# When the contexts of a second attention are loaded, and how queries are spread for the first

## The chip, the cores and the metric

The kernel runs on one core of one Trainium2 chip. The metric is the device time of one execution in microseconds; lower is better. Times are given for timed runs and for one execution taken with the hardware profiler.

## What is computed

One layer of a decoder on x (32 batches of 56 tokens, width 128) with a context of 1500 tokens per batch. Three blocks follow each other, each with a residual and a layer norm:

```python
x = _layernorm(x + attn(x))        # 16 heads of width 8, causal, with a reflection recurrence, gates
x = _layernorm(x + xattn(x, ctx))  # one head: softmax(q k^T) v over 1500 context tokens per batch
x = _layernorm(x + ffn(x))         # a further self attention, then 8 experts, the top 2 weighted
```

The attention over the context has keys and values that are linear in the context:

```python
q = query @ Wq.T + bq; k = key @ Wk.T + bk; v = value @ Wv.T + bv
w = softmax(q @ k.T * scale)
return w @ v
```

The first attention's logits of a query at t come from keys and queries that earlier tokens have reflected. Within chunks of 8 tokens they are made step by step; between chunks by products of the chunk's transformed queries and keys.

## The kernel before, in words

All work is in one program with one written-out stream of instructions per engine, tied by semaphores. Nothing is scheduled by a compiler: each engine does its instructions in the order of the code, and a wait holds all that stands behind it on that engine. Tokens are handled in 16 tiles of two batches (112 tokens), heads times width on the partitions. The 32 batches also fall into two halves of 16, half 0 and half 1.

*First attention.* Reflection rounds (`products`, `reflect` on VectorE, `reduce_U` and `reduce_S` on TensorE) run over both halves. The products between chunks are "far units": 22 per half (`far` on TensorE, L1537; 64 small matmuls each), in an order of chunks c = 1 to 6, first two units with spread queries, then two with transformed keys. "Spread" means that each query value is written to four slots, masked by quads of partitions, so that one matmul serves four heads (`spread_queries`; on ScalarE for half 0, on VectorE for half 1, L1088). Half 0's far units run among half 1's rounds; half 1's begin when the rounds are over. Then the loop `body_a` goes over tiles i = 0 to 15, with a skew of up to five tiles between steps. TensorE turns the probabilities (L1619), makes the output product of tile i - 2 (L1628), the second attention's queries of tile i - 5 (L1633), the value product of tile i - 1 (L1647), and turns the normed tile i - 4 (L1660). VectorE scales probabilities (L1132), norms (L1145 to L1155), and in tiles 1 to 7 makes the softmax of half 1; GpSimd makes the root for the norm (L556, L558), which VectorE's L1145 waits for. Six remaining steps of far units of half 1 are spread over the first six tiles.

*Second attention.* `body_b` goes over tiles. VectorE turns both batches of the next tile's context (`turn`, L1116), then takes the maximum of the scores (L1205); TensorE makes scores (`scores_b`, L1572, closed by `beyond_b`, L1578, which counts b_sc), turned probabilities (L1679) and value products (L1690, counts b_pv). Contexts are used as they are, with the weights folded into the queries (`xwqk`).

*SyncE's queue.* All loads are issued by SyncE on one queue, in the order of its code. `context(i, u)` loads tile i's context, 1344 KB and 156 KB, and for the first five tiles 36 KB more, into slot i % 5 of `ctxr`. `keep_queries(h)` copies half h of the queries to DRAM (`qkeep`), once `b_qxe` counts 8 tiles of queries, and `queries(i)` reads tile i's queries back in another layout into one of two buffers of `qtr` (four DMAs of 56 KB); from tile 2 on it first waits until the scores of tile i - 1 are made. The slots of `ctxr` lie in one memory region with arrays of the first attention: slots 0 to 3 with those that are done when the last far unit and the last decay have been added; slot 4 with `pa` and `paT`, the probabilities of the first attention. The semaphore `a_pv` counts the first attention's value products, `a_wo` its output products.

TensorE's own instructions also reach it by DMA, in blocks of 16 KB on a queue that the profile calls q8 instruction.

Of the kernel before, what the change touches and what calls it, by code (L numbers as in the profile page):

```python
# [8 lines left out]
ALU = mybir.AluOpType  # L9
# [10 lines left out]
T8 = 8  # L20
NK = NS // T8
GB = NB // CH
HB = NB // 2
# [4 lines left out]
SLOTS = 5  # L28
# [7 lines left out]
NU = 4 * (NK - 2) + 2  # L36
# [64 lines left out]
def far_unit(u):  # L101

    return u // 4 + 1, u // 2 % 2 == 1, u % 2
# [41 lines left out]
def build(nc, a, out):  # L145

    ctx = ExitStack()
    with ctx:
        def sb(name, shape, dtype=F32):
            return ctx.enter_context(nc.sbuf_tensor(name, shape, dtype))  # L150
# [13 lines left out]
        quad_mask = sb("quad_mask", [128, 4])  # L164
# [107 lines left out]
        vq = [qx[:, h * HB * (NK - 1) * T8:(h + 1) * HB * (NK - 1) * T8].rearrange("p (b c t) -> p b c t", c=NK - 1, t=T8) for h in range(2)]  # L272
# [79 lines left out]
        def _(sp):  # L352
# [23 lines left out]
            def context(i, u):  # L376
                sp.dma_start(ctxr[0:CE, u], ctx_v[i][0:CE]).then_inc(b_ctx[u], 16)
                sp.dma_start(ctxr[CE:CR, u], ctx_v[i][CE:CR]).then_inc(b_ctx[u], 16)
                if i < SLOTS:
                    sp.dma_start(ctxr[CR:128, u], ctx_v[i][0:128 - CR]).then_inc(b_ctx[u], 16)  # L380

            def keep_queries(h):
                sp.wait_ge(b_qxe, NT // 2 * (h + 1))
                ts = slice(h * (NTOK // 2), (h + 1) * (NTOK // 2))
                for k in range(4):
                    sp.dma_start(qkeep[:, k, ts], qx[JL * k:JL * k + JL, ts]).then_inc(b_qk[h], 16)

            def queries(i):
                sp.wait_ge(b_qk[2 * i // NT], 64)
                if i >= 2:  # L390
                    sp.wait_ge(b_sc, i - 1)
                for g in range(4):
                    sp.dma_start(qtr[JL * g:JL * g + JL, i % 2], qkeep[:, :, i * TP:(i + 1) * TP]).then_inc(b_qte[i % 2], 16)

            for i in range(NT):
                if i == SLOTS - 1:
                    keep_queries(0)
                    queries(0)
                    queries(1)
                    sp.wait_ge(a_pv, NT)  # L400
                    sp.wait_ge(a_wo, NT)
                if i == SLOTS:
                    queries(2)
                    keep_queries(1)
                if i >= SLOTS:
                    queries(i - 2)
                    sp.wait_ge(b_pv, i - SLOTS + 1)
                context(i, i % SLOTS)
# [574 lines left out]
        def _(dve):  # L983
# [100 lines left out]
            def spread_queries(lo, hi):  # L1084

                dve.wait_ge(s_K, 2 * NR)
                dve.wait_ge(s_far, 10 if hi == 4 else NU)
                dve.tensor_tensor(qxp[:, :, lo - 1:hi - 1].rearrange("p b c t x -> p b (c t) x"),  # L1088
                                  vq[1][:, :, lo - 1:hi - 1, :].rearrange("p b c t -> p b (c t)").unsqueeze(3).broadcast_to([128, HB, 3 * T8, 4]),
                                  quad_mask[:, :].unsqueeze(1).unsqueeze(1).broadcast_to([128, HB, 3 * T8, 4]), ALU.mult).then_inc(s_qb, 1)  # L1090

            products(0)
            products(1)
# [10 lines left out]
                    sums(0, m // 2 - 5)  # L1104
            reflect(2 * NR - 2)
            reflect(2 * NR - 1)
            spread_queries(1, 4)
            spread_queries(4, NK)

            def turn(i, b):  # L1110
# [299 lines left out]
        def _(pe):  # L1410
# [98 lines left out]
            def far(half, u):  # L1509

                c, keys, q = far_unit(u)
                W, bank, done = T8 * c, far_bank(half, u), NU * half + u
                if u == 0:
                    pe.wait_ge(s_K, NR * half + NR - 4)
                    if half == 0:
                        pe.wait_ge(s_prep_ev, 5)
                    else:
                        pe.wait_ge(s_prep_ev, NPREP)
                        pe.wait_ge(s_X, 2 * NR)
                        pe.wait_ge(s_fe, NU)  # L1520
                elif u >= (2 if half == 0 else 4):
                    pe.wait_ge(s_fe, done - 1)
                if keys:
                    pe.wait_ge(s_ex, (NK - 2) * half + c)
                    x = exp_slots[((NK - 2) * half + c - 1) % 4].rearrange("p b x t -> p b (x t)")
                else:
                    if half == 0:
                        pe.wait_ge(s_qx, 1 if c < 3 else 2)
                    else:
                        pe.wait_ge(s_qb, 1 if c < 4 else 2)  # L1530
                    x = qxp[:, :, c - 1].rearrange("p b t x -> p b (t x)")
                K = tok(kT)
                for i in range(HB // 2):
                    b = half * HB + q * (HB // 2) + i
                    for g in range(4):
                        rs = slice(32 * g, 32 * g + 32)
                        mm = pe.matmul(ps[rs, bank, i * W:(i + 1) * W], x[rs, q * (HB // 2) + i, :], K[rs, b, 0:W],  # L1537
                                       start=True, stop=True, tile_position=(32 * g, 32 * g))
                mm.then_inc(s_far, 1)
# [430 lines left out]
```

## Time and profile before

| | |
|---|---|
| median of 3 timed runs | 713.05 us (712.94 to 717.41) |
| the profiled execution, its own time | 711.43 us |
| span of its instructions | 709.6 us |
| mean granted TensorE clock | 0.925 |
| TensorE, matmuls | 615.0 us busy, 87% |
| VectorE | 441.3 us, 62% |
| ScalarE | 296.3 us, 42% |
| GpSimd | 175.2 us, 25% |
| moved by DMA | 44.82 MB, of it 43.56 MB on SyncE's queue |

The profiled execution lies 1.6 us below the median of the timed ones, and 1.8 us of it lie around the span. Busy shares are means over stages of different kind; the reflection rounds, the first attention's tiles (about 170 to 275 us), the second attention (to about 420 us), the third and the experts each have their own limit. A granted clock of 1.00 is TensorE's full 2.4 GHz, 0.50 its lower level of 1.2 GHz.

### The profile page before, as it was taken

The numbers are of one execution on the slowest core, as the hardware profiler recorded it, in microseconds if no ns is written. First come the engines' busy times: TensorE is split into PE (matmuls) and PEld (weight loads), VectorE is DVE, ScalarE is ACT, GpSimd is POOL, SyncE is SP. The second block draws the span as 40 slices with busy tenths as digits, with TensorE's granted clock in tenths as the row PEclk, the third lists the DMA queues.
The fourth block names the chain that finished last, engine by engine and source line by source line (L and its number), as shares of the span: only waits on it lengthen the run. The fifth ranks groups of instructions, "written<-read, shape, count | busy, mean of one in ns | idle before, by whom it ended". The sixth has DMA issues, their size and how long they took to land.

```text
span 709.6 us, 20838 instructions
## 1 busy us (share of the span) xinstructions
PE 615.0 (87%) x8906; PEld 420.7 (59%) x8906; DVE 441.3 (62%) x827; ACT 296.3 (42%) x596; POOL 175.2 (25%) x330
## 2 busy tenths in 40 slices
PE   5978679785876687999999979888899999999994
PEld 2544346544765574666666667666665666776672
DVE  1688878999266676777777559999733322322244
ACT  3831072223443352444444444544534444444441
POOL 7112222233124451122212431333420100000043
PEclk9999786997567698999999999999989999999998
DMA  4000000000003945798875200000003122211101
GB/s 96 0 1 1 0 3 4 5 1 2 5 4 90 215 108 133 176 208 203 202 189 142 75 2 2 3 2 0 2 1 136 67 81 82 80 22 61 68 14 39
DMA packets 27801, 44.82 MB, mean 63 GB/s; under 512 B 12491, under 2 KB 21373, under 8 KB 27715
## 3 DMA queue, kind: packets, MB, share of 16 engines
q1 hardware_dynamic: 27715, 43.56, 24.3%
q8 instruction: 68, 1.11, 0.7%
q14 instruction: 18, 0.15, 0.1%
HBM read 41.66 MB, written 1.89 MB: 61 GB/s over the span
## 4 chain that ended last, share of the span: by engine, by line
PE 54%; DVE 26%; ACT 8%; issue 8%; POOL 2%; DMA 1%; DVEq 0%; ACTq 0%; POOLq 0%
PE ps L1760 13%; PE ps L1747 11%; PE ps L1572 7%; DVE small L1205 4%; PE ps L1537 4%; ACT R L889 3%; PE ps L1487 2%; PE ps L1619 2%; DVE R L1049 2%; DVE R L1038 2%; DVE R L1053 2%; DVE R L1287 2%; PE ps L1647 2%; PE ps L1423 1%; DVE small L1282 1%
## 5 line engine op out<-in xcount | busy, mean ns | idle before, releaser
L914 ACT ACTIVATE hid<-ps,b1e 128x448 f32<-128x448 f32 x128 | 75.9, 633 | 89.0 <-PE ps L1747 81.0
L1760 PE MATMUL ps<-hid,w2r 128*128 128x448 f32 x256 | 102.3, 543 | 0.8 <-DVE qx L1383 0.8
L1374 DVE TENSOR_TENSOR R<-ps,R 128x448 f32<-128x448 f32 x32 | 20.0, 625 | 107.5 <-PE ps L1760 100.2
L1760 PEld LDWEIGHTS ps<-hid,w2r 128*128 128x128 f32 x256 | 48.5, 191 | 40.3 <-issue 39.5
L1572 PE MATMUL ps<-R,qtr 32*56 32x384 f32 x1024 | 58.1, 514 | 6.1 <-ACT R L889 5.6
L1747 PE MATMUL ps<-xh,w1h 128*128 128x448 f32 x128 | 57.7, 451 | 0.0
L1116 DVE STREAM_TRANSPOSE R<-R 128x1536 f32<-128x1536 f32 x32 | 55.0, 1754 | 0.1
L1487 PE MATMUL ps<-R,blockones 128*128 128x512 f32 (+9 forms) x108 | 40.8, 497 | 8.3 <-DVE R L1038 8.3
L1747 PE MATMUL ps<-xh,w1l 128*128 128x448 f32 x128 | 47.6, 372 | 0.0
L1747 PE MATMUL ps<-xl,w1h 128*128 128x448 f32 x128 | 47.3, 370 | 0.0
L1690 PE MATMUL ps<-R 125*56 125x128 f32 x768 | 45.3, 274 | 0.0
L527 POOL TENSOR_TENSOR early<-R 128x112 f32<-128x112 f32 (+7 forms) x16 | 25.3, 1583 | 78.9 <-DVE R L1053 57.9
L1690 PEld LDWEIGHTS ps<-R 125*56 125x56 f32 x768 | 41.4, 130 | 2.5 <-issue 2.5
L623 POOL TENSOR_TENSOR w1l<-w1r,R 128x512 fp32r<-128x512 f32 x8 | 10.2, 1273 | 122.4 <-DVE R L1227 106.6
L1205 DVE TENSOR_REDUCE small<-ps 120x1 f32<-120x1536 f32 x16 | 28.1, 1755 | 18.4 <-PE ps L1578 18.4
L854 ACT COPY R<-ps 125x480 f32<-125x480 f32 x48 | 25.2, 560 | 24.1 <-PE ps L1679 24.1
L1487 PEld LDWEIGHTS ps<-R,blockones 128*128 128x128 f32 x108 | 20.0, 207 | 25.7 <-issue 13.0
L773 ACT COPY R<-ps 128x64 f32<-128x64 f32 (+5 forms) x44 | 14.6, 333 | 48.8 <-PE ps L1537 48.7
L1537 PE MATMUL ps<-R 32*32 32x8 f32 (+5 forms) x1536 | 22.8, 206 | 11.8 <-issue 8.2
L1537 PEld LDWEIGHTS ps<-R 32*32 32x32 f32 x1536 | 20.0, 126 | 17.8 <-issue 16.9
L538 POOL TENSOR_TENSOR R<-R 128x128 f32<-128x128 f32 (+6 forms) x14 | 19.8, 1415 | 40.9 <-ACT R L773 40.9
L889 ACT ACTIVATE R<-ps,small 120x1536 f32<-120x1536 f32 x16 | 24.7, 1541 | 12.5 <-DVE small L1214 12.5
(281 smaller groups left out, 1279.9 us busy)
## 6 DMA issues: line engine op xcount, KB each, us to landing
R<-in_ctx SPq DMA_DIRECT2D x16, 1344.0 KB
R<-ewk SPq DMA_DIRECT2D x8, 896.0 KB, 5.6
qtr<-qkeep SPq DMA_DIRECT2D x64, 56.0 KB
R<-in_ctx SPq DMA_DIRECT2D x16, 156.0 KB
w1r<-in_L_ffn_W SPq DMA_DIRECT2D x8, 256.0 KB, 5.5
w2r<-in_L_ffn_W SPq DMA_DIRECT2D x8, 256.0 KB, 2.9
res<-in_x SPq DMA_DIRECT2D x1, 896.0 KB, 6.8
qkeep<-qx SPq DMA_DIRECT2D x8, 112.0 KB, 2.0
```

The source lines that it names most:

```text
L527: nc.gpsimd.tensor_tensor(o, groups(kT, half)[:, :, 0:t + 1], groups(qT, half)[:, :, t:t + 1].broadcast_to([128, HB * NK, t + 1]), ALU.mul ...
L854: nc.scalar.copy(pxT[0:CR, j % 2, r * 4 * QP:(r + 1) * 4 * QP], ps[0:CR, 4 + (3 * j + r) % 2, 0:4 * QP])\
L889: nc.scalar.activation(px[0:QP, i % 2].rearrange("p c (g n) -> p g c n", n=JL), ps[0:QP, 0:4, 0:SW].rearrange("p g (c n) -> p g c n", n=JL ...
L914: nc.scalar.activation(hid[:, n % 2, f, :], ps[:, 1 + f, 0:CW], ACT.Relu, bias=b1e[:, e % 2, f:f + 1]).then_inc(m_relu, 1)
L1116: dve.transpose(cT[:, i % 2, b].rearrange("p c k n -> p (c k n)"), ctxr[:, i % SLOTS, b, :]).then_inc(b_tr, 1)
L1205: dve.tensor_reduce(stat(i, MX, 1, QP), ps[0:QP, 0:4, 0:SW], AX.XY, ALU.max).then_inc(b_mx, 1)
L1487: mm = pe.matmul(ps[:, 2 * (n % 2) + lo // 512, 0:hi - lo], blockones[:, :], T_of[kind][:, lo:hi], start=True, stop=True)
L1537: mm = pe.matmul(ps[rs, bank, i * W:(i + 1) * W], x[rs, q * (HB // 2) + i, :], K[rs, b, 0:W], start=True, stop=True, tile_position=(32 * g ...
L1572: pe.matmul(ps[64 * b:64 * b + NS, g, 0:SW], qtr[rs, w, k, b * NS:(b + 1) * NS], cT[rs, w, b, :, k, :], start=(k == 0), stop=(k == 3 and g ...
L1690: mm = pe.matmul(ps[64 * b:64 * b + NS, 7, 0:D], pxT[0:CR, j % 2, c * QP + 64 * b:c * QP + 64 * b + NS], ctxr[0:CR, j % SLOTS, b, c * D:(c ...
L1747: mm = pe.matmul(ps[:, 1 + f, 0:CW], w[:, e % 2, f * 128:(f + 1) * 128], x[:, c * CW:(c + 1) * CW], start=(part == 0), stop=(part == 2))
L1760: mm = pe.matmul(ps[:, out_bank(n), 0:CW], w2r[:, e % 2, f, :], hid[:, n % 2, f, :], start=(f == 0), stop=(f == FC - 1))
```

## The change

Three edits. In SyncE's order, the copy of half 0's queries, the loads of queries 0 and 1, and the wait for the last value product (`a_pv`) now stand behind context 0 and ahead of contexts 1 to 3; the wait for the last output product (`a_wo`) stays ahead of context 4. VectorE's spread of half 1's queries is made for chunk 1, for chunks 2 and 3, and for chunks 4 to 6 in three instructions in place of two, and the count of far units of half 0 for which each waits is lower. TensorE's far units wait for the matching count of `s_qb`.

```diff
             for i in range(NT):
-                if i == SLOTS - 1:
+                if i == 1:
                     keep_queries(0)
                     queries(0)
                     queries(1)
                     sp.wait_ge(a_pv, NT)
+                if i == SLOTS - 1:
                     sp.wait_ge(a_wo, NT)
                 if i == SLOTS:
                     queries(2)
@@
             def spread_queries(lo, hi):
                 dve.wait_ge(s_K, 2 * NR)
-                dve.wait_ge(s_far, 10 if hi == 4 else NU)
+                dve.wait_ge(s_far, min(NU, 4 * hi - 6))
                 dve.tensor_tensor(qxp[:, :, lo - 1:hi - 1].rearrange("p b c t x -> p b (c t) x"),
-                                  vq[1][...].unsqueeze(3).broadcast_to([128, HB, 3 * T8, 4]),
-                                  quad_mask[:, :]....broadcast_to([128, HB, 3 * T8, 4]), ALU.mult).then_inc(s_qb, 1)
+                                  vq[1][...].unsqueeze(3).broadcast_to([128, HB, (hi - lo) * T8, 4]),
+                                  quad_mask[:, :]....broadcast_to([128, HB, (hi - lo) * T8, 4]), ALU.mult).then_inc(s_qb, 1)
@@
-            spread_queries(1, 4)
+            spread_queries(1, 2)
+            spread_queries(2, 4)
             spread_queries(4, NK)
@@
-                        pe.wait_ge(s_qb, 1 if c < 4 else 2)
+                        pe.wait_ge(s_qb, (1, 2, 2, 3, 3, 3)[c - 1])
```

On SyncE before, from inside context 3 on (R is the region of `ctxr`; three DMAs per context, and in brackets what an instruction waits for):

```order
L378 DMA R<-in_ctx 13x2x1536
L380 DMA R<-in_ctx 3x2x1536
L386 DMA qkeep<-qx 32x896 [waits b_qxe]
L386 DMA qkeep<-qx 32x896 x3
L393 DMA qtr<-qkeep 32x4x112 [waits b_qk0]
L393 DMA qtr<-qkeep 32x4x112 x3
L393 DMA qtr<-qkeep 32x4x112 [waits b_qk0]
L393 DMA qtr<-qkeep 32x4x112 x3
L377 DMA R<-in_ctx 112x2x1536 [waits a_wo,a_pv]
L378 DMA R<-in_ctx 13x2x1536
L380 DMA R<-in_ctx 3x2x1536
L393 DMA qtr<-qkeep 32x4x112 [waits b_sc,b_qk0]
```

On SyncE after the change, from the last DMA of context 0 on:

```order
L380 DMA R<-in_ctx 3x2x1536
L386 DMA qkeep<-qx 32x896 [waits b_qxe]
L386 DMA qkeep<-qx 32x896 x3
L393 DMA qtr<-qkeep 32x4x112 [waits b_qk0]
L393 DMA qtr<-qkeep 32x4x112 x3
L393 DMA qtr<-qkeep 32x4x112 [waits b_qk0]
L393 DMA qtr<-qkeep 32x4x112 x3
L377 DMA R<-in_ctx 112x2x1536 [waits a_pv]
L378 DMA R<-in_ctx 13x2x1536
L380 DMA R<-in_ctx 3x2x1536
L377 DMA R<-in_ctx 112x2x1536
```

The copies to `qkeep` and the loads of queries 0 and 1 have moved ahead of contexts 1, 2 and 3, and so has the wait for `a_pv`; context 4, with its wait for `a_wo`, and then queries 2 follow as before.

On VectorE before, from the last reflection to the first tile's probabilities:

```order
L1049 TENSOR_TENSOR R<-ps,R 128x768 [waits s_U]
L1053 TENSOR_TENSOR qx<-qx,R 128x768 [waits s_X]
L1088 TENSOR_TENSOR R<-qx,quad_mask 128x16x96 [waits s_far,s_K] x2
L1132 TENSOR_TENSOR R<-R,rinv 128x14x56 [waits s_rinv]
L1132 TENSOR_TENSOR R<-R,rinv 128x14x56
```

And after:

```order
L1050 TENSOR_TENSOR R<-ps,R 128x768 [waits s_U]
L1054 TENSOR_TENSOR qx<-qx,R 128x768 [waits s_X]
L1089 TENSOR_TENSOR R<-qx,quad_mask 128x16x32 [waits s_far,s_K]
L1089 TENSOR_TENSOR R<-qx,quad_mask 128x16x64 [waits s_far,s_K]
L1089 TENSOR_TENSOR R<-qx,quad_mask 128x16x96 [waits s_far,s_K]
L1134 TENSOR_TENSOR R<-R,rinv 128x14x56 [waits s_rinv]
L1134 TENSOR_TENSOR R<-R,rinv 128x14x56
```

The rows' last number is queries times four slots: one spread of 96 is now one of 32 and one of 64, and that of 96 behind it stays; all stand where the two stood.

## Rows read from the trace of the kernel before

**Rows 1.** The page, part 4: the chain that ended last, by engine.

```profile
PE 54%; DVE 26%; ACT 8%; issue 8%; POOL 2%; DMA 1%; DVEq 0%; ACTq 0%; POOLq 0%
```

**Rows 2.** Windows: stretch, length, engines' busy (instructions), PEclk, DMA share, GB/s.

```profile
170.00:222.00 52.00, 39.92 (x1787) 34.43 (x1788) 25.08 (x51) 20.15 (x55) 16.38 (x22) 0.64 0.02 5
...
224.00:256.00 32.00, 22.37 (x526) 18.75 (x527) 21.88 (x51) 12.51 (x28) 12.62 (x29) 0.73 0.87 199
...
254.00:256.00 2.00, 1.68 (x70) 1.34 (x69) 1.71 (x5) 1.41 (x3) 1.03 (x3) 1.00 0.11 37
...
274.00:276.00 2.00, 0.54 (x6) 0.36 (x6) 1.97 (x4) 0.35 (x1) 0.00 (x0) 0.87 0.86 122
...
276.00:280.00 4.00, 3.40 (x50) 2.15 (x51) 2.70 (x5) 1.63 (x2) 0.00 (x0) 0.50 0.47 114
...
290.00:322.00 32.00, 30.84 (x490) 20.59 (x484) 24.28 (x42) 14.29 (x28) 6.96 (x19) 1.00 0.95 210
```

**Rows 3.** Instruction queue: transfers, MB, share; 170 to 222, then 226 to 240.

```profile
q8 instruction: 14, 0.23, 1.9%
...
q8 instruction: 1, 0.02, 0.6%
```

**Rows 4.** TensorE's timeline: start, us, line, operation, [idle before <- releaser].

```profile
170.69 1.89 PE L1537 MATMUL ps<-R 32*32 32x8 f32 x128 [3.50 <-DVE R L1088]
...
244.76 0.60 PE L1647 MATMUL ps<-R,early 56*32 56x56 f32 x21 [4.20 <-issue]
...
245.53 1.70 PE L1619 MATMUL ps<-ident,R 128*120 128x128 f32 x7
...
258.33 0.93 PE L1619 MATMUL ps<-ident,R 128*120 128x128 f32 x7
...
260.77 0.93 PE L1619 MATMUL ps<-ident,R 128*120 128x128 f32 x7
...
264.48 1.06 PE L1647 MATMUL ps<-R,early 56*32 56x56 f32 x64
```

**Rows 5.** Timeline of VectorE in the first attention.

```profile
168.79 3.52 DVE L1088 TENSOR_TENSOR R<-qx,quad_mask 128x1536 f32<-128x1536 f32 x2
...
238.44 0.18 DVE L1155 BATCH_NORM_AGGREGATE small<-small 112x2 f32<-112x6 f32 x1
...
240.27 0.47 DVE L1145 TENSOR_SCALAR stage<-stage,small 112x128 f32<-112x128 f32 x1 [0.71 <-POOL small L558]
...
241.37 0.18 DVE L1155 BATCH_NORM_AGGREGATE small<-small 112x2 f32<-112x6 f32 x1
...
261.27 0.18 DVE L1155 BATCH_NORM_AGGREGATE small<-small 112x2 f32<-112x6 f32 x1
```

**Rows 6.** Timeline of SyncE's DMA issues.

```profile
224.23 0.33 SPq L377 DMA_DIRECT2D R<-in_ctx  x1
...
255.21 1.73 SPq L386 DMA_DIRECT2D qkeep<-qx  x4
...
259.73 5.59 SPq L393 DMA_DIRECT2D qtr<-qkeep  x8
...
267.12 0.33 SPq L377 DMA_DIRECT2D R<-in_ctx  x1
...
271.44 2.47 SPq L393 DMA_DIRECT2D qtr<-qkeep  x4
```

**Rows 7.** Timeline of all engines at the second attention's start.

```profile
270.61 3.42 DVE L1116 STREAM_TRANSPOSE R<-R 128x1536 f32<-128x1536 f32 x2
...
278.12 1.57 PE L1572 MATMUL ps<-R,qtr 32*56 32x384 f32 x16 [0.60 <-ACT R L889]
...
283.44 0.25 PE L1578 MATMUL ps<-edge 1*56 1x36 f32 x4
...
287.90 0.90 PE L1572 MATMUL ps<-R,qtr 32*56 32x384 f32 x16 [0.48 <-DVE R L1116]
...
292.00 0.25 PE L1578 MATMUL ps<-edge 1*56 1x36 f32 x4
```

More of the change, by code:

```diff
@@ L1086, in spread_queries @@
                 dve.wait_ge(s_K, 2 * NR)
-                dve.wait_ge(s_far, 10 if hi == 4 else NU)
+                dve.wait_ge(s_far, min(NU, 4 * hi - 6))
                 dve.tensor_tensor(qxp[:, :, lo - 1:hi - 1].rearrange("p b c t x -> p b (c t) x"),
-                                  vq[1][:, :, lo - 1:hi - 1, :].rearrange("p b c t -> p b (c t)").unsqueeze(3).broadcast_to([128, HB, 3 * T8, 4]),
-                                  quad_mask[:, :].unsqueeze(1).unsqueeze(1).broadcast_to([128, HB, 3 * T8, 4]), ALU.mult).then_inc(s_qb, 1)
+                                  vq[1][:, :, lo - 1:hi - 1, :].rearrange("p b c t -> p b (c t)").unsqueeze(3).broadcast_to([128, HB, (hi - lo) * T8, 4]),
+                                  quad_mask[:, :].unsqueeze(1).unsqueeze(1).broadcast_to([128, HB, (hi - lo) * T8, 4]), ALU.mult).then_inc(s_qb, 1)
             products(0)
```

## The prediction

> **What bounds the kernel now.** I read four views in this order. The chain that ended last [rows 1] is over half TensorE with VectorE second: no engine is the bound throughout, so each stage has to be read by itself. The windows [rows 2] come next. From 170 to 222 us, the first attention's far products, TensorE works through 1787 matmuls with the DMA engines almost idle (share 0.02); from 224 to 256 us, most of the same attention's second half, it does 526 while the DMA share is 0.87: contexts 0 to 3 are arriving. Then the instruction queue [rows 3]: 14 transfers of 16 KB in the first stretch, so one for every 1787 / 14 = 128 matmuls and about 52 / 14 = 3.7 us apart; TensorE's program is fetched by the same DMA engines. From 226 to 240 us one is served. Last the timelines. TensorE halts inside a run of value products with no semaphore to wait for, 4.20 us "issue" before 244.76 [rows 4], and restarts slowly: the probabilities' transposes take 1.70 us there and 0.93 us later. I read this stop as a fetch that stands behind context data. What runs behind it is the second attention, whose tiles then follow each other in 8.9 us, and each tile needs two transfers: its context (for VectorE's turn and the value product) and its queries (for the scores).
>
> **The change, part by part.**
>
> *Queries spread in three instructions.* TensorE sat idle 3.50 us for the first of the two spreads, which take 3.52 us together, 1.76 each, for 1536 elements [rows 4, 5]. The first is now 512 elements: 1.76 / 3 = 0.6 us; half of it, 0.9, is the upper end, if much of an instruction's time is fixed. TensorE starts 1.76 - 0.6 = 1.15 us earlier (0.9 at the upper end). The second spread (1024 elements, 1.2 us) is first needed by the fifth far unit, several us later, and the third later still; the one added instruction costs VectorE some 0.05 us ahead of work that nobody waits for. The lower waits on s_far cost and gain nothing, as all 22 units of half 0 were counted before VectorE reached the spread. The shift carries: between 170 and 222 us TensorE is the late engine. Gain 1.15 us.
>
> *Contexts 1 to 3 leave the first attention.* Only context 0 is loaded there. The 4.20 us stop and the slow restart should go. What is late next is not TensorE: VectorE's statistics and GpSimd's root take turns, and VectorE's aggregate of one tile follows that of the tile before by 241.37 - 238.44 = 2.93 us, with a wait for GpSimd in it [rows 5], in a place with no stop. From 241.37 to 261.27 five tiles took 19.90 us; at 2.93 they take 14.65. Gain 5.25 us. Ends: nothing, if the stop has another cause; and 19.90 - 5 x 2.44 = 7.7 us, if TensorE's own distance (258.33 to 260.77 [rows 4]) should rule. The aggregate's is the nearer, since this loop is the slower of the two and was not under a stop where I read it. Together with the spread the last value product, which ended at 264.48 + 1.06 = 265.5, ends at 265.5 - 6.4 = **259.1**.
>
> *The queue behind it.* SyncE's order is now context 0, the copies of the queries to DRAM, queries 0 and 1, a wait for the last value product, contexts 1, 2, 3, a wait for the last output product (1.5 us later, hidden: the three issues take as long), context 4, queries 2. The copies and queries 0 and 1 took from 255.21 to 259.73 + 5.59 = 265.3 [rows 6]; their condition, the first half's queries, comes in tile 12, about 8 us earlier than before, so SyncE is free at some 257 and is not late for 259.1. Queries 0 arrive well before the first scores.
>
> How long do four contexts take? Before, contexts 0 to 3 were issued from 224.23 on [rows 6], and the last bytes moved in the window 254 to 256, at 37 GB/s [rows 2]: 31.8 us. Contexts 1 to 4 are the same twelve DMAs. Context 4 is therefore in at 259.1 + 31.8 = 290.9. That alone would do, as VectorE turns it a tile later. But queries 2 stand behind it. They are issued after the first scores (about 265) and go through the same queue; before, they were issued at 271.44, 4.3 us behind context 4, and at 274 to 276 the queue was still moving small pieces at 122 GB/s with a share of 0.86 [rows 2, 6]. Their 224 KB at that rate are 1.8 us; part of it fills engines that the last pieces of a context leave free, so I add 1.4: **292.3**. Tile 2's scores need them, and began at 287.90 [rows 7]. Late by 4.4 us.
>
> The Trainium skill's page "DMA: Bandwidth & Descriptors" (section "Queues, rings and completion order") says that each DMA engine takes the descriptors of one ring in order; by that rule queries 2 cannot pass, as I have assumed.
>
> Is anything else later? Context 1 takes between 7 us (its share of the batch, 31.8 / 4 = 8, less the tail) and 10 us (context 4 alone, issued 267.12, with the queue busy until 276 [rows 2, 6]). VectorE would turn it at 270.61 - 6.4 = 264.2 [rows 7] and gets it at 269, late by 5 us; tile 1's scores move from 278.12 - 6.4 to about 276.7 and end at 282.3, long before 292.3. So this delay is swallowed by the one for queries 2, and not added. Contexts 2 and 3, at intervals of 8 us, come within 1 us of their turn.
>
> *The clock.* TensorE now idles from about 286 to 292. Before, an idle time ahead of tile 1 (274.4 to 278.1, broken by a short piece of work) left it at a granted clock of 0.50 from 276 to 280, its lower level of 1.2 GHz [rows 2], and tile 1's scores took 283.44 + 0.25 - 278.12 = 5.6 us against 292.00 + 0.25 - 287.90 = 4.35 us of tile 2 [rows 7]. That slow piece falls now on tile 2: 1.2 us more.
>
> **Sum.** 4.4 + 1.2 = **+5.6 us**. Against the profiled execution of 711.43 us this is 717.0; the median of the three timed runs is 713.05, 1.6 above it, and on that scale the time is **718.7**. A measurement of this kernel tells about 1% (7.1 us) from no change. From tile 3 on nothing moves further: queries 3 are behind the second copy, 2.5 us after queries 2, and are needed 9.8 us after them; contexts 5 on are issued as tiles are finished. The MoE's weights keep their distance.
>
> **Rivals.**
>
> *The batch or its order is kinder.* If queries 2 were not held by context 4, the contexts bind: scores of tile 1 at 276.7, those of tile 2 some 9.8 us after (278.12 to 287.90 [rows 7]), 286.5: -1.4 us, 711.7. For it: contexts alone moved faster than in a batch. Against it: one queue, and small pieces seen only behind the context. Chance 0.12. That all loads hide and the 6.4 us stay (706.7) needs contexts 1 and 2 in 5 us and 10 us; 0.03.
>
> *The stop stays (slower side).* If TensorE's 4.20 us is not the loads' doing, the value product ends at 265.5 - 1.15 = 264.4, queries 2 land at 297.6, and with 1.2 the sum is 297.6 - 287.9 + 1.2 = +10.9, 724.0. It decides as soon as less than 4 of the 5.25 us come. Against: one transfer served in 14 us beside one in 3.7 [rows 3]. Chance 0.08.
>
> Here the Trainium skill speaks against this change: "Runtime: NRT & Kernel Launch", section "Instruction fetch mechanics", has the sequencer fetch the next 16 KiB block while the present one runs, at a cost "mostly hidden". By that the stop would be something else and this rival would hold; the rows of the instruction queue have the blocks' size right and the hiding wrong where matmuls are this short.
>
> *Fetches behind a deep queue.* The same mechanism in the second attention: a tile there is about one block of instructions (490 matmuls in 32 us, 3.6 tiles, are 136 a tile [rows 2]), a tile lasts 8.9 us, and under load 14 us saw one block. If TensorE halts 1 us a tile for the first six tiles: +11.6, 724.7. Against: from 290 to 322 the DMA share is 0.95 already and TensorE is busy 30.84 of 32 us. Chance 0.12.
>
> **How the numbers follow.** Forecast 0.63 (own range +2.5 to +9: T between 257 and 261, the batch between 30 and 33 us, the clock's price 0 to 2), kinder 0.12, all hidden 0.03, stop stays 0.08, fetches 0.12, other 0.02. Slower by over 7.1 us: both slow rivals 0.20 and a sixth of the forecast, 0.10: 0.30. Faster by over 7.1 us: 0.02. Within: 0.68. The range reaches from the kinder rival, 711.5, to the slow ones, 725.
>
> **What the profile after would show.** The first spread 0.6 us and TensorE's wait some 2.3 us; no issue wait over 1 us after context 0 is in (about 234); the last value product near 259; VectorE idle about 5 us for context 1; TensorE idle 5 to 6 us before tile 2's scores, which wait for queries 2, with a clock of 0.50 behind it; 8.9 us per tile as before. Wrong if queries 2 land before context 4 is in, if tile 2's scores follow tile 1's at under 11 us, or if TensorE still halts for several us with only one context in the queue.

## The result and the profile after

The changed kernel takes **719.18 us** (median of 9 runs, 717.15 to 720.34), the kernel before, in the same sessions, 714.25 us (9 runs, 712.15 to 717.41). The ratio is 1.0057, interval [1.0037, 1.0077]: slower by 0.6%; the two medians are 4.9 us apart. (The ratios, here and below, are not the quotients of the two medians, which would be 1.0069 here; they differ from those by up to 0.3%.) That is inside the 1% that I had called the reach of a measurement; with nine runs on each side the sign can still be told.

The profiled execution took 719.03 us, its span is 717.2 us. Up to VectorE's first spread the programs are alike, and yet this stretch took 168.79 us in the one execution and 171.61 in the other: 2.8 us of plain scatter. So I count every time from the start of the first spread, which both programs make.

| from the start of the first spread, us | before | after | difference |
|---|---|---|---|
| TensorE starts the far products | 1.91 | 0.84 | -1.07 |
| last value product of the first attention ends | 96.75 | 90.33 | -6.42 |
| scores of tile 1 begin | 109.33 | 108.81 | -0.52 |
| scores of tile 2 begin | 119.11 | 125.18 | +6.07 |
| scores of tile 3 begin | 127.58 | 135.89 | +8.31 |
| scores of the last tile begin | 234.80 | 243.11 | +8.31 |
| from there to the end of the span | 306.05 | 302.51 | -3.54 |

The first step gains, the second attention's start loses more, the steady part keeps what it was given, and the rest, in which no code is changed, is shorter. The sum, -6.42 + 14.73 - 3.54, is +4.8.

The start of the far products (the first attention's products between chunks), in the timelines of VectorE and TensorE after:

```profile
171.61 3.59 DVE L1089 TENSOR_TENSOR R<-qx,quad_mask 128x512 f32<-128x512 f32 x3
...
172.44 1.74 PE L1539 MATMUL ps<-R 32*32 32x8 f32 x117 [2.44 <-DVE R L1089]
```

Three spreads take 3.59 us where two took 3.52, and TensorE's wait is 2.44 where it was 3.50 [rows 4, 5].

The stretch behind it, the far products, is not free of stops. TensorE's "issue" waits there in the kernel before, from 168 to 222 us (sum, times, longest):

```profile
PE ps L1537 <- issue: 9.3, 7, 2.0
```

In the changed kernel they are 9.6 us in 9. The DMA engines are all but idle there (share 0.02 [rows 2]), so TensorE can stop for a block of its program without any context on the move. The profile logs each transfer on q8, and in all twelve traces of this document every "issue" wait of TensorE of over 1 us between 165 and 270 us ends 1.2 to 1.6 us after a block has arrived, though blocks come no oftener than every 3.3 us or so. The 4.20 us stop of [rows 4] too: its block moves from 242.02 to 243.30, and TensorE goes on at 244.76. What the prediction took for a fetch is one.

Windows of the kernel after: stretch, length, busy of the engines (instructions), PEclk, DMA share, GB/s.

```profile
228.00:262.00 34.00, 30.62 (x822) 25.53 (x822) 27.29 (x61) 17.66 (x42) 20.32 (x42) 0.82 0.29 74
...
291.00:296.00 5.00, 0.00 (x0) 0.00 (x0) 0.88 (x2) 0.00 (x0) 0.00 (x0) 0.90 1.07 260
...
299.20:302.00 2.80, 2.80 (x28) 1.01 (x34) 0.20 (x1) 0.56 (x1) 0.00 (x0) 0.52 0.53 138
...
308.00:340.00 32.00, 30.84 (x481) 19.31 (x468) 23.92 (x39) 14.20 (x28) 6.54 (x18) 1.00 0.87 210
```

In the first attention's second half TensorE now does 822 matmuls in 34 us, against 526 in 32, with a DMA share of 0.29 against 0.87 [rows 2]. From 291 to 296 it does nothing while the DMA engines move 260 GB/s; behind that it runs at a granted clock of 0.52, its lower level of 1.2 GHz. From 308 on it is busy 30.84 of 32 us, exactly as before.

TensorE's waits from 222 to 262 us after: line <- releaser, sum, times, longest.

```profile
PE ps L1630 <- DVE stage L1152: 6.3, 6, 3.4
PE ps L1649 <- issue: 0.8, 1, 0.8
```

The 4.20 us of "issue" [rows 4] are gone, and in this stretch only 0.8 us are left; what is late is VectorE's normalisation, as expected of a loop whose late engine is no longer TensorE.

SyncE's issues after:

```profile
226.40 0.33 SPq L377 DMA_DIRECT2D R<-in_ctx  x1
...
250.07 1.73 SPq L386 DMA_DIRECT2D qkeep<-qx  x4
253.59 5.36 SPq L393 DMA_DIRECT2D qtr<-qkeep  x8
262.00 0.33 SPq L377 DMA_DIRECT2D R<-in_ctx  x1
...
267.85 5.81 SPq L393 DMA_DIRECT2D qtr<-qkeep  x4
273.70 8.93 SPq L386 DMA_DIRECT2D qkeep<-qx  x4
```

SyncE has queries 0 and 1 out by 258.95, waits for the last value product, and issues contexts 1 to 4 from 262.00 to 267.76. Queries 2 follow, and issuing itself is now slow: 5.81 us for four against 2.47 [rows 6], and 8.93 for the second copy against 1.73 for the first. The first two loads of queries 2 still go out in some 0.6 us each, the last two take 2.2 and 2.3: a queue that can hold no more would look like this, but how much it holds was not measured.

VectorE and TensorE after, around the end of the first attention and the first tiles of the second:

```profile
257.66 0.18 DVE L1157 BATCH_NORM_AGGREGATE small<-small 112x2 f32<-112x6 f32 x1
...
260.57 0.18 DVE L1157 BATCH_NORM_AGGREGATE small<-small 112x2 f32<-112x6 f32 x1
...
260.87 1.07 PE L1649 MATMUL ps<-R,early 56*32 56x56 f32 x64
...
272.89 3.44 DVE L1118 STREAM_TRANSPOSE R<-R 128x1536 f32<-128x1536 f32 x2 [5.82 <-DMA R<-in_ctx]
...
280.42 1.58 PE L1574 MATMUL ps<-R,qtr 32*56 32x384 f32 x16 [0.60 <-ACT R L890]
280.73 3.44 DVE L1118 STREAM_TRANSPOSE R<-R 128x1536 f32<-128x1536 f32 x2 [0.64 <-DMA R<-in_ctx]
...
285.83 0.25 PE L1580 MATMUL ps<-edge 1*56 1x36 f32 x4
...
296.79 1.57 PE L1574 MATMUL ps<-R,qtr 32*56 32x384 f32 x16 [6.98 <-DMA qtr<-qkeep]
...
303.11 0.25 PE L1580 MATMUL ps<-edge 1*56 1x36 f32 x4
...
307.50 0.90 PE L1574 MATMUL ps<-R,qtr 32*56 32x384 f32 x16 [0.41 <-ACT R L890]
```

They answer to [rows 5] and [rows 7]. VectorE waits 5.82 us for context 1, then 0.64 for context 2. TensorE waits 6.98 us for queries 2 ahead of tile 2's scores, and these take 303.36 - 296.79 = 6.57 us where they took 4.35. That is the loss.

The shorter rest, in windows of the stretch from 100 to 125 us behind the last tile's first scores. Before:

```profile
503.59:528.59 25.00, 22.70 (x270) 17.34 (x270) 12.07 (x42) 11.44 (x24) 6.73 (x16) 0.85 0.00 1
```

After:

```profile
514.72:539.72 25.00, 21.88 (x230) 16.54 (x220) 14.00 (x48) 12.96 (x29) 7.20 (x17) 1.00 0.01 2
```

The code is the same there; the granted clock is 0.85 in one execution and 1.00 in the other. In the profiles of nine of the experiments below (all but the loads alone, which had 303.19) this rest took, in rising order, 302.39, 302.47, 302.49, 302.80, 302.88, 303.11, 303.11, 305.24 and 305.92 us. The two long ones are the spread alone (305.92), which keeps the order of loads of the kernel before, and queries 2 behind two contexts (305.24). In these two the clock of the same 25 us is 0.86, in the loads alone and the other seven 0.96 to 1.00. So 3 us hang on whether the clock stays up in a stretch far behind the change. Whether that is chance, or comes from when the stretch begins, no run here tells.

### The profile page after: what moved, and what is told of

It is laid out like the page before. It is cut to its first block, busy times and chain, and to the rows that moved or that the text cites. A ratio compares the mean times of both kernels' runs of the same rounds, so it can differ in the third digit from the quotient of the medians.

```text
span 717.2 us, 20839 instructions
## 1 busy us (share of the span) xinstructions
PE 616.6 (86%) x8906; PEld 418.8 (58%) x8906; DVE 442.0 (62%) x828; ACT 296.9 (41%) x596; POOL 177.1 (25%) x330
## 4 chain that ended last, share of the span: by engine, by line
PE 51%; DVE 25%; ACT 8%; issue 7%; DMA 4%; POOL 3%; SPq 0%; DVEq 0%; ACTq 0%; POOLq 0%
PE ps L1762 13%; PE ps L1749 11%; PE ps L1574 7%; PE ps L1539 4%; DMA qtr<-qkeep 4%; DVE small L1207 3%; ACT R L890 3%; PE ps L1489 2%; DVE R L1050 2%; DVE R L1289 2%; DVE R L1039 2%; DVE R L1054 2%; PE ps L1425 2%; PE ps L1621 2%; DVE small L1284 1%
## 5 line engine op out<-in xcount | busy, mean ns | idle before, releaser
L1489 PE MATMUL ps<-R,blockones 128*128 128x512 f32 (+9 forms) x108 | 42.6, 515 | 6.6 <-DVE R L1039 6.6
L1574 PEld LDWEIGHTS ps<-R,qtr 32*56 32x56 f32 x1024 | 16.0, 129 | 24.4 <-issue 20.6
```

The costliest lines, as they stand in the source:

```text
L1489: mm = pe.matmul(ps[:, 2 * (n % 2) + lo // 512, 0:hi - lo], blockones[:, :], T_of[kind][:, lo:hi], start=True, stop=True)
L1574: pe.matmul(ps[64 * b:64 * b + NS, g, 0:SW], qtr[rs, w, k, b * NS:(b + 1) * NS], cT[rs, w, b, :, k, :], start=(k == 0), stop=(k == 3 and g ...
```

## The experiments

All times are compared with the kernel before; a cut of code is against the changed kernel unless another is named. "vp" stands for the end of the first attention's last value product, counted from the first spread (before 96.75, after 90.33).

### The two halves of the change apart

**The spread alone** (the kernel before, with VectorE's and TensorE's part of the change):

```diff
-            spread_queries(1, 4)
+            spread_queries(1, 2)
+            spread_queries(2, 4)
```

> The kernel before with the spread of half 1's queries in three instructions alone; the loads stay as they were. Theory (the forecast's): TensorE's wait for the first spread falls from 3.5 to about 2.4 us and the time by 1.1 us (0.15%), while the 4 us stop of TensorE at about 240 us stays. Rival 1 (the shift is eaten by the next fetch of instructions): the wait falls and the last value product stands where it was, 0 us. Rival 2 (the spread carries the gain of the first attention): the last value product comes 5 us or more earlier.

Measured: 712.02 against 714.83 us, ratio 0.9968 [0.9935, 1.0001]. TensorE starts 1.07 us earlier, but vp is 96.77, what it was. TensorE's stops in its timeline:

```profile
247.78 0.59 PE L1648 MATMUL ps<-R,early 56*32 56x56 f32 x21 [4.22 <-issue]
...
255.37 0.88 PE L1648 MATMUL ps<-R,early 56*32 56x56 f32 x49 [1.60 <-issue]
```

In this profile the gain at the start was gone before any context was on the move. In the run of value products that TensorE begins at 220.02 in the kernel before, the lead is 51.23 - (223.06 - 172.03) = 0.2 us. It was lost in the stops of the far products, which scatter: with the spread in three instructions ten profiles reach this place 49.07 to 51.48 us after the first spread (mean 50.1), with two instructions two profiles reach it at 51.23 and 52.43, and the code up to there is the same within each group. So the spread seems to be worth its microsecond on average and is lost in the scatter of a single profile. The ratio leaves room for anything from nothing to 4.6 us.

**The loads alone** (the kernel before, with SyncE's order of the change):

```diff
-                if i == SLOTS - 1:
+                if i == 1:
                     keep_queries(0)
                     queries(0)
                     queries(1)
                     sp.wait_ge(a_pv, NT)
+                if i == SLOTS - 1:
                     sp.wait_ge(a_wo, NT)
```

> The kernel before with SyncE's new order alone; the spread stays in two instructions. Theory: from the first spread's start to the last value product's end 96.75 - 5.3 = 91.4 us, no issue wait of TensorE over 1 us there; then contexts 1 to 4 and queries 2 in a row, tile 2's scores about 35 us after context 1 is issued, at half the clock; in all about 6 us slower than before, some 1 us slower than with both parts. Rival (the loads have nothing to do with the stop): about 96 us to the last value product and 11 us slower than before.

Measured: 719.1 against 714.83 us, ratio 1.0075 [1.0042, 1.0108]. The whole change is in here. No "issue" wait of 1 us or more is left behind 222 us, and vp is 92.96, 3.8 us earlier and not the 5.25 of my term. The place where the rest is lost lies ahead of the loads, in the kernel before and in this one:

```profile
220.02 0.60 PE L1647 MATMUL ps<-R,early 56*32 56x56 f32 x29 [0.50 <-issue]
...
221.21 0.61 PE L1648 MATMUL ps<-R,early 56*32 56x56 f32 x29 [0.50 <-issue]
```

From the first spread to here it is 51.23 us before and 52.43 in this run, with the same code and idle DMA engines; from here to vp it is 45.52 us before and 40.53 in this run. The loads alone are thus worth 5.0 us in the stretch in which they were moved. The waits from 262 to 302 us:

```profile
PE ps L1573 <- DMA qtr<-qkeep: 8.1, 1, 8.1
DVE R L1117 <- DMA R<-in_ctx: 6.5, 3, 5.3
```

The two halves (0 and 3.8 at vp) add up to less than the whole (6.4). With the scatter of the far products, 2.4 us between profiles of the same code, single profiles can't tell whether anything is missing.

### What stops TensorE: how many contexts

**All four contexts early, each issued when the one before has landed**, with the spread of the change. It has the load of before without the depth of its queue.

```diff
             for i in range(NT):
-                if i == 1:
+                if 1 <= i < SLOTS - 1:
+                    sp.wait_ge(b_ctx[i - 1], 48)
+                if i == SLOTS - 1:
                     keep_queries(0)
                     queries(0)
                     queries(1)
                     sp.wait_ge(a_pv, NT)
-                if i == SLOTS - 1:
                     sp.wait_ge(a_wo, NT)
```

> Contexts 0 to 3 all loaded early, as before the change, but each issued only when the one ahead of it has landed; the spread in three instructions. The same bytes pass in the first attention, the queue never holds more than one context. Theory A (a fetch of instructions waits for what is queued ahead of it): with one context queued it waits about 3 us as with two contexts early; no stop over 1.5 us at tile 9 or later, and from tile 9's transposes to the last value product's end 21.5 to 23 us. Theory B (it is enough that the DMA engines are busy): the 4 us stop comes back somewhere in tiles 9 to 15 and that stretch takes 25 us or more. Either way the loads last to about 260 us, so the first scores may wait 2 to 5 us for queries 0; in all 0 to 7 us faster than before under A, 0 to 4 slower under B.

Measured: 710.96 against 715.85 us, ratio 0.9963 [0.9932, 0.9994]; vp 98.40. TensorE's stops:

```profile
242.01 0.59 PE L1650 MATMUL ps<-R,early 56*32 56x56 f32 x21 [3.56 <-issue]
...
250.32 0.87 PE L1650 MATMUL ps<-R,early 56*32 56x56 f32 x49 [1.37 <-issue]
...
261.50 0.61 PE L1650 MATMUL ps<-R,early 56*32 56x56 f32 x28 [2.89 <-issue]
```

The stops are nearly as long with one context in the queue at a time. Depth is not what makes them; a context on the move is enough. The stops came back as under theory B, but the kernel is not slower, as B had it: in the profiles vp and the last tile's scores come 1.7 and 1.3 us later than before, and the rest is 2.9 us shorter, in the stretch whose clock no experiment explains.

**Three contexts early** (contexts 0 to 2, then queries 0 and 1, the wait, context 3, queries 2, context 4):

```diff
-                if i == 1:
+                if i == 3:
                     keep_queries(0)
                     queries(0)
                     queries(1)
                     sp.wait_ge(a_pv, NT)
                 if i == SLOTS - 1:
                     sp.wait_ge(a_wo, NT)
+                    queries(2)
                 if i == SLOTS:
-                    queries(2)
                     keep_queries(1)
```

> Contexts 0, 1 and 2 early and all at once, contexts 3 and 4 behind the last value product, queries 2 between them. Theory A: a queue of three contexts at the fetch near 235 us brings back a stop of 2 to 4 us, tile 9 to the last value product 24 to 26 us, 1 to 4 us slower than with two early. Theory B, the same sign; but if nothing comes back (21.5 to 22.5 us) then only the fourth context's load, or the place of the fetch in the batch, makes the stop, and the kernel is as fast as with two early.

Measured: 707.86 against 715.85 us, ratio 0.9914 [0.9882, 0.9946]; vp 94.87. One stop of the long kind is there:

```profile
243.87 0.59 PE L1649 MATMUL ps<-R,early 56*32 56x56 f32 x21 [5.05 <-issue]
```

**Two contexts early** (contexts 0 and 1, queries 0 and 1, the wait, context 2, then queries 2 and contexts 3 and 4):

```diff
-                if i == 1:
+                if i == 2:
                     keep_queries(0)
                     queries(0)
                     queries(1)
                     sp.wait_ge(a_pv, NT)
+                if i == 3:
+                    queries(2)
                 if i == SLOTS - 1:
                     sp.wait_ge(a_wo, NT)
                 if i == SLOTS:
-                    queries(2)
                     keep_queries(1)
```

> Contexts 0 and 1 loaded early, contexts 2 to 4 behind the last value product, queries 2 behind context 2. Theory (a fetch of TensorE's instructions stands behind context data, so the stop depends on how long the loads last): loads last to about 242 us; a stop of 0 to 3 us near 240 and none near 251, the first spread to the last value product 90 to 94 us; VectorE's wait for context 1 is gone; in all 4 to 8 us faster than before. Rival (any load there brings back the whole stop and its half clock): 96 us to the last value product, and no more than 2 us faster than before.

Measured: **704.72** against 714.83 us, ratio 0.9876 [0.9831, 0.992]: faster than both kernels. In the profiles, counted from the first spread, it is 9.2 us: 5.95 up to the last tile's scores, and 3.25 in the rest, which go with the clock there (0.97 against 0.85). vp is 89.18, no later than with one context early. TensorE's waits from 222 to 262 us, and behind them its only wait for queries up to 302 us, at tile 4:

```profile
PE ps L1631 <- DVE stage L1153: 6.8, 4, 3.6
PE ps L1663 <- issue: 0.7, 1, 0.7
...
300.60 0.90 PE L1575 MATMUL ps<-R,qtr 32*56 32x384 f32 x16 [0.50 <-DMA qtr<-qkeep]
```

So the number of early contexts has a step between two and three. The queues show the same, data (q1) and instruction (q8): packets, MB, share of the engines. Before, 226 to 244 us:

```profile
q1 hardware_dynamic: 756, 4.23, 100.5%
q8 instruction: 2, 0.03, 0.9%
```

Three early, the same stretch:

```profile
q1 hardware_dynamic: 733, 4.04, 98.6%
q8 instruction: 2, 0.03, 0.9%
```

Four early and paced:

```profile
q1 hardware_dynamic: 520, 2.80, 60.0%
q8 instruction: 2, 0.03, 1.0%
```

Two early:

```profile
q1 hardware_dynamic: 576, 3.15, 75.1%
q8 instruction: 3, 0.05, 1.4%
```

After the change (229 to 247 us):

```profile
q1 hardware_dynamic: 233, 1.24, 25.5%
q8 instruction: 3, 0.05, 1.4%
```

Where TensorE stopped, two blocks of its program arrived in these 18 us; where it did not, three. The paced kernel moved less data here than the one with two early and still got only two: the two early contexts (1.54 MB each) are all in by 244 us, and the four paced ones still coming. A count of two or three blocks is a small one, but the distance of the first two blocks behind 226 us says the same in all twelve traces: 9.5 to 10.0 us in the four kernels with three or four early contexts, which all have the long stop (9.73 before), and 5.0 to 6.1 us in the eight with one or two, which don't. The late block does not move slowly. Its transfer took 1.3 to 1.7 us in the four, 1.0 to 1.4 in the eight; it begins late.

### What holds tile 2: the place of queries 2

**Queries 2 behind context 1**, the second copy behind context 4:

```diff
                     sp.wait_ge(a_pv, NT)
+                if i == 2:
+                    queries(2)
                 if i == SLOTS - 1:
                     sp.wait_ge(a_wo, NT)
                 if i == SLOTS:
-                    queries(2)
                     keep_queries(1)
```

> The changed kernel with queries 2 issued behind context 1 and ahead of contexts 2 to 4, and the second copy of queries behind context 4 as before. Theory (queries 2 behind four contexts are what costs): TensorE no longer waits 7 us for queries before tile 2's scores; these start 9.5 to 10.5 us after tile 1's instead of 16.4, at or near the full clock, and the kernel is 7 to 9 us faster than the changed one, so 2 to 4 us faster than before; VectorE's wait of about 6 us for context 1 stays. Rival (the batch of contexts binds by itself): contexts 2 and 3 are now late for VectorE, pushed back by 2 us, the wait moves there, and the gain is under 3 us: still slower than before.

Measured: 712.57 against 714.83 us, ratio 0.9987 [0.9955, 1.0019]. The wait for queries 2 is gone, but another has come, and I had not expected it. SyncE's issues and the waits for contexts:

```profile
269.06 3.25 SPq L393 DMA_DIRECT2D qtr<-qkeep  x4
272.35 0.60 SPq L377 DMA_DIRECT2D R<-in_ctx  x1
...
282.97 3.44 DVE L1119 STREAM_TRANSPOSE R<-R 128x1536 f32<-128x1536 f32 x2 [6.64 <-DMA R<-in_ctx]
```

Queries 2 take the buffer of queries 0, so SyncE waits for the first scores, and contexts 2 to 4, queued behind that wait, are issued only from 272.35 on. Meanwhile the queue runs dry. Tile 2's scores come 121.61 - 107.77 = 13.8 us after tile 1's, against 16.4 in the changed kernel and 9.8 before.

**Queries 2 behind contexts 1 and 2**, so that context 2 is on its way during that wait:

```diff
                     sp.wait_ge(a_pv, NT)
+                if i == 3:
+                    queries(2)
                 if i == SLOTS - 1:
                     sp.wait_ge(a_wo, NT)
                 if i == SLOTS:
-                    queries(2)
                     keep_queries(1)
```

> The changed kernel with queries 2 issued behind contexts 1 and 2 and ahead of 3 and 4, so that SyncE's wait for the first scores no longer leaves the queue empty, as it did when they stood behind context 1 alone. Theory (where queries 2 stand in the one queue decides): TensorE's wait for queries before tile 2 is gone or under 1 us; contexts bind in its place (VectorE waits about 6 us for context 1, 1 us for context 2, up to 3 us for context 3), tile 2's scores start 10 to 12 us after tile 1's in place of 16.4, and the kernel is 4 to 7 us faster than the changed one, so within 3 us of before. Rival (the queue is full whatever the order): tile 2's scores 14 us or more after tile 1's.

Measured: 712.14 against 713.17 us, ratio 0.9993 [0.9969, 1.0017], an interval that does not touch that of the change [1.0037, 1.0077]. Two lines moved in SyncE's order take back 0.6%. Tile 2's scores follow in 118.81 - 108.44 = 10.4 us, with no wait for their queries:

```profile
287.37 0.90 PE L1575 MATMUL ps<-R,qtr 32*56 32x384 f32 x16 [0.48 <-ACT R L891]
...
297.45 0.90 PE L1575 MATMUL ps<-R,qtr 32*56 32x384 f32 x16 [2.00 <-DMA qtr<-qkeep]
```

They also run at full clock: 0.90 us for sixteen matmuls, against 1.57 in the changed kernel. What is left are 5.12 us of VectorE for context 1, 1.43 and 1.86 us for the next two contexts, and 2.00 us of TensorE for queries 3.

**Queries 2 by ScalarE's queue**, everything else as changed:

```diff
                 if i == SLOTS:
-                    queries(2)
                     keep_queries(1)
@@ ScalarE, ahead of the second attention's first probabilities
+                if i == 0:
+                    act.wait_ge(b_qk[0], 64)
+                    act.wait_ge(b_sc, 1)
+                    for g in range(4):
+                        act.dma_start(qtr[JL * g:JL * g + JL, 0], qkeep[:, :, 2 * TP:3 * TP]).then_inc(b_qte[0], 16)
```

> The changed kernel, with queries 2 issued on ScalarE's queue as soon as the first scores are made, in place of SyncE's; every other DMA stands where it was. Theory (queries 2 wait because they stand behind four contexts in one queue): from another queue they land within 10 us of their issue, TensorE's wait for queries before tile 2 is gone, tile 2's scores start 9.5 to 11 us after tile 1's, and the kernel is 5 to 9 us faster than the changed one. Rival (the DMA engines as such are full, whatever the queue): queries 2 land little earlier than behind the contexts, and the wait of about 7 us stays to more than half.

Measured: 713.54 against 715.85 us, ratio 0.998 [0.9956, 1.0004]. Issue and wait in the timeline:

```profile
267.93 2.60 ACTq L889 DMA_DIRECT2D qtr<-qkeep  x4
...
290.42 1.57 PE L1578 MATMUL ps<-R,qtr 32*56 32x384 f32 x16 [3.54 <-DMA qtr<-qkeep]
```

SyncE's second copy, now right behind the four contexts:

```profile
268.23 1.74 SPq L386 DMA_DIRECT2D qkeep<-qx  x4
```

And in the view of DMA issues from 262 to 300 us (number, KB each, median us from issue to landing):

```profile
qtr<-qkeep ACTq DMA_DIRECT2D x4, 56.0 KB, 16.1
```

Half of the 6.98 us is left, in a queue that holds nothing else: 16.1 us where the theory had under 10. So another queue does not free a small load from four contexts on the same sixteen engines. How the delay divides between order and sharing can't be read from this run, since ScalarE issued queries 2 at 100.45 us from the first spread and SyncE at 96.24 in the changed kernel. Issued as early, they might have come in time.

**Two contexts early, queries 2 last**: the kernel with two early, with queries 2 back behind context 4.

```diff
-                if i == 3:
-                    queries(2)
                 if i == SLOTS - 1:
                     sp.wait_ge(a_wo, NT)
                 if i == SLOTS:
+                    queries(2)
                     keep_queries(1)
```

> Contexts 0 and 1 early, as in the fastest order so far, but queries 2 again behind contexts 2, 3 and 4. Theory: queries 2 land 25 to 28 us after the last value product, tile 2's scores 13 to 15 us after tile 1's in place of 9.3, and 1 to 2 us more for the half clock; 4 to 7 us slower than with queries 2 behind context 2, so 2 to 5 us faster than before. Rival (what made the changed kernel slow was the late context 1, not queries 2): no more than 1 us slower than with queries 2 behind context 2.

Measured: 710.13 against 713.17 us, ratio 0.996 [0.9933, 0.9987]. The order of queries 2 alone costs 0.996 - 0.9876 = 0.8% or 6 us, with context 1 early and vp at 90.09:

```profile
288.51 1.57 PE L1574 MATMUL ps<-R,qtr 32*56 32x384 f32 x16 [5.75 <-DMA qtr<-qkeep]
```

**Two early, context 2 right behind queries 1**, ahead of the wait for the last value product:

```diff
                 if i == 2:
                     keep_queries(0)
                     queries(0)
                     queries(1)
-                    sp.wait_ge(a_pv, NT)
                 if i == 3:
+                    sp.wait_ge(a_pv, NT)
                     queries(2)
```

> As with two contexts early, but context 2 is issued right behind queries 1, before the wait for the last value product; contexts 3 and 4 behind queries 2. Theory (the slots of contexts 1 to 3 are free since the far units ended, and by then TensorE's last tiles fetch few instructions): the first attention as short as with two early, context 3 no longer just in time, 1 to 2 us faster than with two early, so 9 to 11 us faster than before. Rival: context 2's load meets the last tiles' fetches or the loads of queries 0 and 1, and the first scores come 1 to 3 us later: same as or slower than with two early.

Measured: 704.93 against 715.85 us, ratio 0.9861 [0.9816, 0.9905]; vp 89.69. The 1 to 2 us that I expected over the kernel with two early (0.9876) can't be seen; the two can't be told apart. These two are the fastest that I found, 1.2 to 1.4% under the kernel before and 1.8 to 2% under the changed one.

## Why the prediction was right, and where its sizes were off

**Spread, 1.15 us earlier.** TensorE started 1.07 us earlier. That this shift carries was argued from TensorE's being the late engine between 170 and 222 us. The argument overlooked the stops there, 9.3 us in 7: with the spread alone the lead was down to 0.2 us at their end and gone at the last value product (96.77 against 96.75). Over all profiles it carries on average, within a scatter as large as itself.

**Contexts out of the first attention, 5.25 us, vp at 259.1.** vp ended at 90.33, on the clock of the execution before 168.79 + 90.33 = 259.1. With the loads gone, VectorE's aggregates are 260.57 - 257.66 = 2.91 us apart, the 2.93 of my term. The sum of both terms, 6.4, was met, and that it was met so closely is in part luck, as the far products ahead of it scatter by 2.4 us. For the loads alone it is 3.8 us at vp and 5.0 in the stretch from which they were taken. The mechanism is borne out by the number of early contexts: behind 222 us no stop of over 0.8 us with one or two, stops of 3.56 to 5.05 us with three or four, paced or not. Queue depth is not needed for it: in the paced kernel TensorE halts for 3.56 us with one context in the queue at a time. The link to the fetch, which the prediction had inferred from one row, is shown by the blocks' arrivals: each stop ends 1.2 to 1.6 us behind one. The rival in which the stop stays is out. Here the row speaks against what the Trainium skill, "Runtime: NRT & Kernel Launch", section "Instruction fetch mechanics", has of the fetch's cost, "mostly hidden": 4.20 us in one stop [rows 4].

**Contexts 1 to 4 and queries 2: 33.2 us from vp.** Measured 296.79 - 262.00 = 34.8 us. VectorE waited 5.82 us for context 1 (I had said 5) and 0.64 for context 2 (under 1), and tile 1's delay was swallowed. The term is right in kind, 1.6 us short in size. That queries 2 were issued later (267.85 and not about 265) and slowly is not the reason: the last of them was out at 273.66, and in the log of transfers their first small piece moves at 286.97. The batch kept its pace: the 960th of its 1024 large pieces moves 27.3 us after the first issue, 27.0 in the batch before. What was too small lies behind that. The last pieces and queries 2 took 34.8 - 27.3 = 7.5 us, where 31.8 + 1.4 - 27.0 = 6.2 was allowed. The second copy, queries 3 and context 5 are also in the queue by then, and what each of them costs stays open. Tile 2 was late by 6.07 us instead of 4.4. The place of queries 2 in the queue is what costs: 10.4 us between the tiles' scores with queries 2 behind two contexts, 117.48 - 102.36 = 15.1 with two contexts early and queries 2 last. But they are slow beside four contexts from a queue of their own too (16.1 us).

**The clock, 1.2 us.** TensorE ran tile 2's scores at its lower level, as expected behind an idle stretch; it cost 6.57 - 4.35 = 2.2 us. This is the term that was most off. I had priced it by tile 1 before, which took 5.6 us; in tile 2 it lasted longer.

**Nothing from tile 3 on.** The distance from tile 3 to the last tile is 107.2 us in both. The rival of fetches behind a deep queue, 1 us a tile, did not show.

**The sum, +5.6 us.** Tile 3's scores came 8.3 us late, 2.7 more than forecast: 1.7 from the end of the batch and queries 2, 1.0 from the clock. That the time measured, 719.18 us, is within 0.5 us of the 718.7 is luck: it is owed to the 3.5 us by which the rest of the program was shorter, a term that I had at nothing. The step of which the prediction speaks, against the kernel before, is +4.9 us between medians, where 5.6 was forecast. Mechanism, sign and range were right; the two terms on the path were a third short. The rival of a kinder batch (1.4 us less than before) fails at its first condition, as queries 2 were held to the batch's end and beyond.

## What to carry to other kernels

A transfer that is moved out of a phase in which it disturbs something has to be placed again in the phase where it lands: look at what stands behind it in the same queue, and put the small load that is needed soonest ahead of the large ones, but behind one that can travel while the small one waits for its buffer. "All early" and "all late" are seldom the only choices; here the disturbance had a step between two and three early contexts, and both halves of the gain were to be had together. A wait called "issue" on TensorE in a stretch of very short matmuls is a question to its instruction queue: see whether a block arrives just ahead of its end.

## What the runs showed of the hardware

- In runs of short matmuls TensorE stops for its next 16 KB block even with idle DMA engines: 9.3 us in 7 waits, the longest 2.0 us, in the far products of the kernel before, up to 2.5 us each in the other traces. Every stop of over 1 us ends 1.2 to 1.6 us after a block's arrival.
- With data on the DMA engines the stops get longer, and need no deep queue for it. Behind 222 us the longest is 3.56 us with one context at a time, 4.20 and 4.22 us with four queued, 5.05 us with three; with one or two early contexts none is over 0.8 us.
- Issuing DMAs can slow down on SyncE: four copies of 112 KB took 8.93 us to issue behind four contexts and queries 2, 1.74 us behind the four contexts alone (queries 2 being on ScalarE's queue), 1.73 us in an empty queue. Four loads of queries took 5.81 us behind four contexts and 2.47 behind one; ScalarE's own queue, empty at the same time, took 2.60 us for the same four.
- A small transfer in a queue of its own, beside four contexts in another, still took 16.1 us from issue to landing; over the whole changed kernel the median of such loads is 3.3 us.
- What an idle time costs TensorE behind it varied: the scores' first sixteen matmuls took 1.57 us behind 6.98, 5.75 and 3.54 us of waiting, 0.90 behind 2.00 and 0.48 us, and, in tile 1 of the kernel before, 1.57 behind 0.60 us, with longer idle times shortly before [rows 7]. In the changed kernel the whole of tile 2's scores took 6.57 us, mostly at the lower level, against 4.35 at the upper one before.
